# The gate's logits by four column groups and one adding product

**Profiler page.** One profiled execution on the slowest core, in us unless ns is written; L12 is line 12 of the kernel. 1 busy time (PEld: TensorE's weight loads), 2 busy tenths in 40 slices (PEclk: granted clock), 3 DMA queues, 4 the chain that ended last, 5 costly groups with the idle time before them and its releaser, 6 DMA issues.

```text
span 453.2 us, 8116 instructions
## 1 busy us (share of the span) xinstructions
PE 431.5 (95%) x3284; PEld 369.5 (82%) x3284; DVE 258.3 (57%) x558; ACT 219.8 (48%) x367; POOL 94.7 (21%) x91
## 2 busy tenths in 40 slices
PE   1999999999999999999999979999999999999993
PEld 1568878877788687899889779898897998998972
DVE  3778984378553878872653732836437146255370
ACT  4777666444354432354643714737337155354470
POOL 1089832132001000052100460030300300201001
PEclk9999999999999999999999989999999999999998
DMA  7875180000000009994999999999897696830000
GB/s 257 266 215 159 18 250 1 0 0 2 1 1 0 2 13 405 390 368 119 345 404 390 409 396 344 407 404 390 320 387 278 235 340 250 309 120 20 1 0 29
DMA packets 46303, 93.41 MB, mean 206 GB/s; under 512 B 3442, under 2 KB 3588, under 8 KB 46261
## 3 DMA queue, kind: packets, MB, share of 16 engines
q1 hardware_dynamic: 42679, 84.49, 51.9%
q0 software_dynamic: 2592, 6.47, 4.4%
q10 hardware_dynamic: 990, 1.84, 1.3%
HBM read 82.57 MB, written 10.99 MB: 206 GB/s over the span
## 4 chain that ended last, share of the span: by engine, by line
PE 94%; DMA 1%; issue 1%; DVE 1%; ACT 1%; POOL 0%; SPq 0%; ACTq 0%; POOLq 0%
PE ps_s L997 35%; PE ps_p L997 32%; PE ps_t L997 23%; PE ps_t L1052 2%; DMA raw<-in_w_tok 1%; PE ps_t L1151 1%; PE ps_p L1206 1%; PE ps_t L1066 1%; DVE wout_lo L743 1%; ACT xt L581 0%; POOL out L563 0%; ACT wtok_hi L588 0%; ACT wout_hi L694 0%; DVE hm_lo L743 0%; DVE xTe L926 0%
## 5 line engine op out<-in xcount | busy, mean ns | idle before, releaser
L997 PE MATMUL ps_s<-xTe,ring 128*128 128x150 f32 x1024 | 136.4, 293 | 3.4 <-issue 2.7
L997 PEld LDWEIGHTS ps_s<-xTe,ring 128*128 128x128 f32 x1024 | 133.4, 191 | 6.0 <-issue 6.0
L743 DVE TENSOR_TENSOR wout_lo<-ring,wout_hi 128x512 fp32r<-128x512 f32 x128 | 84.3, 689 | 24.3 <-ACT wout_hi L694 23.9
L694 ACT ACTIVATE wout_hi<-ring 128x512 fp32r<-128x512 f32 x128 | 78.6, 626 | 9.5 <-PE ps_t L997 3.4
L704 ACT ACTIVATE hmT<-ps_s 128x600 f32<-128x600 f32 x32 | 21.5, 671 | 107.4 <-PE ps_s L997 107.4
L743 DVE TENSOR_TENSOR hm_lo<-hmT,hm_hi 128x512 fp32r<-128x512 f32 x32 | 22.1, 691 | 78.5 <-ACT hm_hi L698 78.5
L997 PE MATMUL ps_t<-wout_hi,hm_hi 128*128 128x512 f32 x128 | 51.7, 404 | 0.5 <-DVE wout_lo L743 0.5
L997 PE MATMUL ps_t<-wout_lo,hm_hi 128*128 128x512 f32 x128 | 50.0, 391 | 0.0
L997 PE MATMUL ps_t<-wout_hi,hm_lo 128*128 128x512 f32 x128 | 49.9, 390 | 0.0
L558 POOL DMA_INDIRECT out<-eorow,to_idx x8 | 8.1, 1015 | 147.3 <-DVE eorow L966 73.9
L997 PEld LDWEIGHTS ps_t<-wout_hi,hm_hi 128*128 128x128 f32 x128 | 24.0, 188 | 8.6 <-DVE wout_lo L743 3.4
(11 more groups left out here) (168 smaller groups left out, 715.9 us busy)
## 6 DMA issues: line engine op xcount, KB each, us to landing
ring<-in_wi SPq DMA_DIRECT2D x32, 1024.0 KB, 14.1
ring<-in_wout SPq DMA_DIRECT2D x32, 1024.0 KB, 14.2
xt<-in_x SPq DMA_DIRECT2D x8, 480.0 KB, 4.3
xs_rows<-vsb SPq DMA_DIRECT2D x8, 301.2 KB, 5.1
raw<-in_w_tok SPq DMA_DIRECT2D x4, 512.0 KB, 7.0
out<-h SPq DMA_DIRECT2D x8, 240.0 KB
h_rows<-h SPq DMA_DIRECT2D x8, 240.0 KB
xrow<-xs_rows ACTq DMA_DIRECT2D x6, 300.0 KB, 7.2
```

What stands on the lines that cost most here:

```text
L694: nc.scalar.activation(wouts[0][:, n % WB], ring[s][:, n % 4], ACT.Copy).then_inc(wo_hi, 1)
L743: return nc.vector.tensor_tensor(lo, src, hi.bitcast(F32), ALU.subtract)
L997: return nc.tensor.matmul(o, a, b, start=first, stop=last, **kw)
```

**Timings so far.**

| | us |
|---|---|
| runs of the kernel before | 453.81, 454.24, 456.70 |
| median | 454.24 |
| the profiled execution's own time | 454.98 |
| its span in the profile | 453.2 |
| TensorE busy | 431.5 (95%) |
| VectorE busy | 258.3 (57%) |
| ScalarE busy | 219.8 (48%) |
| GpSimd busy | 94.7 (21%) |

**Reference program.**

```python
h = tok(x)                                     # layer norm, 1024 -> 512, layer norm
h = h + attn(_layernorm(h))                    # 16 heads of 32 channels, elu + 1 features
tokens = _layernorm(h).reshape(-1, 512)
logits = tokens @ gate_weight.T                # (960, 8)
probs = softmax(logits); top1 = argmax(logits)
mask = one_hot(top1, 8)
ranks = cumsum(mask, axis=0) - 1               # kept where ranks < capacity
hmid = gelu(dispatch @ wi); eout = hmid @ wo
h = h + combine(eout, probs, ranks)
```

**Modification.** The centred gate weights stand padded with zeros from 8 to 32 columns, and each of the four channel blocks is multiplied into its own group of 32 PSUM partitions, with the turned rows moving. A new step `gate_part` (ScalarE) copies the 128x120 result to `gp`, and a new step `gate_sum` (TensorE) multiplies `gp`, stationary, with a 128x8 indicator matrix, which adds the four parts and turns them into 120x8. Readers of the logits take them from column 128 of the same bank. `tT_copy` waits for `gp_ps` in place of `g_ps`. Two tables in the constants are stored once instead of once per tile and broadcast when read. PLAN has new times for nearly all steps.

```diff
@@ PLAN (excerpt; nearly all other lines have new times too)
-    "dispatch": (201.06, 207.82, 208.81, 210.79, 211.78, 213.06, 214.05, 215.04,),
+    "dispatch": (198.12, 199.79, 205.73, 207.23, 208.56, 209.60, 210.93, 212.15,),
-    "gate": (163.68, 166.50, 172.02, 185.68, 193.23, 200.07, 202.22, 209.80,),
-    "gate_copy": (166.13, 169.97, 175.27, 188.34, 196.14, 201.46, 203.56, 212.63,),
+    "gate": (161.34, 168.15, 177.12, 182.08, 189.27, 197.00, 199.45, 206.89,),
+    "gate_copy": (165.10, 175.64, 180.80, 186.52, 193.71, 200.04, 201.56, 209.10,),
+    "gate_part": (162.58, 168.75, 178.36, 183.43, 190.17, 197.90, 200.05, 207.49,),
+    "gate_sum": (163.22, 175.09, 180.25, 184.16, 191.35, 199.16, 200.83, 208.27,),
-    "pick": (189.28, 204.40, 211.59,),
+    "pick": (187.46, 201.82, 209.34,),
-    "rank_last": (212.77,),
+    "rank_last": (210.64,),
-    "t_turn": (132.48, 157.52, 166.01, 179.08, 186.67, 197.01, 199.58, 207.33,),
+    "t_turn": (156.23, 160.85, 164.85, 170.23, 184.45, 194.97, 197.34, 205.24,),
@@ constants
-    c[:, CO_REV:CO_REV + NT * E] = np.tile(E - np.arange(E), NT)
-    c[:, CO_OFF:CO_OFF + NT * E] = np.tile(CAP * np.arange(E), NT)
+    c[:, CO_REV:CO_REV + E] = E - np.arange(E)
+    c[:, CO_OFF:CO_OFF + E] = CAP * np.arange(E)
+    c[:, CO_IND:CO_IND + E] = r[:, None] % DH == np.arange(E)[None]
@@ tiles
-        gsb = place("gsb", [P, KC, E])
+        gsb = place("gsb", [P, KC, DH])
+        gp = nc.alloc_sbuf_tensor_at("gp", [P, TT], F32, offset=ksum_at)
@@ GpSimd
+            nc.gpsimd.memset(gsb[:, :, E:DH], 0.0).then_inc(gate_clear, 1)
@@ ScalarE
+                elif step == "gate_part":
+                    act.wait_ge(gp_ps, i + 1)
+                    if i == 0:
+                        act.wait_ge(kq_rdy, 2 * KC)
+                    else:
+                        act.wait_ge(g_ps, i)
+                    nc.scalar.activation(gp[:], ps_p[:, bank["gate", i], 0:TT], ACT.Copy).then_inc(gp_sb, 1)
                 elif step == "tT_copy":
                     act.wait_ge(tT_ps, i + 1)
                     if i >= 1:
-                        act.wait_ge(g_ps, i)
+                        act.wait_ge(gp_ps, i)
@@ VectorE
                 elif step == "gate_copy":
                     dve.wait_ge(g_ps, i + 1)
-                    nc.vector.tensor_copy(logits[:, i], ps_p[0:TT, bank["gate", i], 0:E]).then_inc(lg_sb, 1)
+                    nc.vector.tensor_copy(logits[:, i], ps_p[0:TT, bank["gate", i], P:P + E]).then_inc(lg_sb, 1)
@@ TensorE
                 elif step == "gate":
...
+                    if i == 0:
+                        pe.wait_ge(gate_clear, 1)
+
                     for k in range(KC):
-                        ins = mm(ps_p[0:TT, bank[step, i], 0:E], t2T[:, k], gsb[:, k], k == 0, k == KC - 1)
-                    ins.then_inc(g_ps, 1)
+                        ins = mm(ps_p[DH * k:DH * (k + 1), bank[step, i], 0:TT], gsb[:, k], t2T[:, k], True, True)
+                    ins.then_inc(gp_ps, 1)
+                elif step == "gate_sum":
+
+                    pe.wait_ge(gp_sb, i + 1)
+                    mm(ps_p[0:TT, bank["gate", i], P:P + E], gp[:], cst[:, CO_IND:CO_IND + E], True, True).then_inc(g_ps, 1)
```

More of the change, by code:

```diff
@@ L57 @@
 PLAN = {
[L58 to L68, removed]
-    "bias": (13.10,),
[L70 to L75, removed]
-    "dispatch": (201.06, 207.82, 208.81, 210.79, 211.78, 213.06, 214.05, 215.04,),
@@ L77 @@
-    "embed": (17.14, 26.93, 33.96, 40.26, 46.56, 57.07, 90.95, 101.70,),
-    "embed_b": (22.69, 30.08, 37.47, 43.77, 49.79, 60.30, 93.76, 106.27,),
-    "gate": (163.68, 166.50, 172.02, 185.68, 193.23, 200.07, 202.22, 209.80,),
-    "gate_copy": (166.13, 169.97, 175.27, 188.34, 196.14, 201.46, 203.56, 212.63,),
[L81 to L92, removed]
+    "aT_hi": (48.22, 56.50, 59.76, 63.56, 105.73, 109.65, 111.70, 123.23,),
@@ new lines @@
+    "aT_lo": (49.90, 60.25, 60.97, 66.18, 108.59, 112.38, 115.20, 124.13,),
+    "a_norm": (40.36, 48.86, 57.43, 60.40, 76.27, 106.37, 108.96, 119.17,),
+    "a_rec": (39.27, 47.64, 56.61, 58.04, 70.01, 93.50, 108.17, 118.49,),
+    "a_root": (38.72, 46.66, 54.16, 57.14, 69.46, 91.65, 105.27, 117.94,),
+    "a_stats": (37.32, 45.21, 51.24, 55.47, 67.74, 71.48, 103.87, 116.54,),
+    "a_turn": (45.76, 55.29, 59.06, 62.29, 105.03, 108.26, 110.44, 122.53,),
+    "att_hi": (118.26, 127.56, 154.75, 163.48, 175.35, 182.34, 189.53, 197.26,),
@@ new lines @@
+    "att_lo": (119.16, 129.17, 155.65, 164.38, 176.25, 183.24, 190.64, 199.32,),
+    "attend": (116.46, 125.76, 152.95, 161.68, 173.55, 180.54, 187.73, 195.46,),
+    "bc": (103.69, 163.51,),
+    "bias": (13.10,),
+    "bias_add": (22.98,),
+    "bias_mid": (16.68,),
+    "bias_sum": (19.13,),
+    "den": (96.47, 156.72,),
+    "den_copy": (98.07, 158.32,),
+    "den_inv": (99.71, 159.29,),
+    "dispatch": (198.12, 199.79, 205.73, 207.23, 208.56, 209.60, 210.93, 212.15,),
+    "embed": (16.34, 24.68, 33.16, 39.46, 46.20, 56.27, 90.15, 100.90,),
@@ new lines @@
+    "embed_b": (21.89, 28.19, 36.67, 42.97, 49.35, 59.50, 92.96, 105.47,),
+    "gate": (161.34, 168.15, 177.12, 182.08, 189.27, 197.00, 199.45, 206.89,),
+    "gate_copy": (165.10, 175.64, 180.80, 186.52, 193.71, 200.04, 201.56, 209.10,),
+    "gate_mean": (55.73,),
+    "gate_mid": (57.75,),
+    "gate_part": (162.58, 168.75, 178.36, 183.43, 190.17, 197.90, 200.05, 207.49,),
+    "gate_sum": (163.22, 175.09, 180.25, 184.16, 191.35, 199.16, 200.83, 208.27,),
+    "gb": (30.98, 32.07,),
+    "gb_copy": (32.41, 33.42,),
@@ new lines @@
+    "h_affine": (34.37, 40.72, 48.29, 52.43, 60.00, 68.53, 100.92, 113.59,),
+    "h_norm": (28.80, 39.01, 44.75, 51.48, 58.12, 67.58, 99.97, 112.64,),
+    "h_rec": (28.12, 36.01, 44.07, 50.80, 55.05, 66.90, 99.29, 111.96,),
+    "h_root": (27.57, 34.11, 43.04, 50.25, 54.50, 64.65, 98.71, 111.41,),
+    "h_stats": (24.94, 31.24, 39.72, 48.06, 52.40, 62.55, 96.01, 109.31,),
+    "index": (197.88, 207.10, 212.33,),
+    "kq": (77.81, 82.33, 87.61, 92.89, 137.06, 142.98, 147.62, 152.90,),
+    "ksum": (74.75, 79.45, 84.73, 90.01, 134.78, 142.08, 144.74, 150.02,),
@@ L93 @@
     "mask": (
-        113.18, 113.88, 114.58, 115.28, 120.80, 121.50, 122.20, 122.90, 130.40, 131.10, 131.80, 132.50, 157.78,
-        158.95, 159.65, 160.35, 172.47, 173.17, 173.87, 174.57, 179.34, 180.04, 180.74, 181.44, 186.24, 186.94,
-        187.64, 188.58, 194.04, 194.74, 195.44, 196.38,
-    ),
-    "near": (192.46, 205.76, 212.89,),
-    "pick": (189.28, 204.40, 211.59,),
-    "place": (199.11, 208.10, 213.33,),
-    "project": (123.77, 151.45, 159.35, 167.49, 179.57, 187.16, 194.22, 203.21,),
@@ L102 @@
-    "q_div": (106.09, 106.81, 107.53, 108.25, 167.09, 167.81, 168.53, 169.25,),
+        111.15, 113.10, 113.80, 114.50, 120.00, 120.70, 121.40, 122.10, 131.94, 132.64, 133.34, 139.44, 156.49,
+        157.19, 157.89, 158.59, 170.49, 171.19, 171.89, 172.59, 177.38, 178.08, 178.78, 179.48, 184.42, 185.12,
+        185.82, 186.76, 191.61, 192.31, 193.01, 193.95,
+    ),
+    "near": (200.28, 203.70, 211.89,),
+    "pick": (187.46, 201.82, 209.34,),
+    "place": (196.53, 206.01, 211.19,),
+    "project": (122.97, 150.16, 158.06, 165.36, 177.46, 184.94, 191.64, 201.12,),
@@ L103 @@
+    "q_div": (105.29, 106.01, 106.73, 107.45, 165.34, 166.06, 166.78, 167.50,),
     "qk": (
-        69.11, 72.47, 75.11, 77.75, 80.39, 83.03, 85.67, 88.31, 129.84, 132.97, 135.61, 138.25, 140.89, 143.53,
-        146.17, 148.81,
+        68.31, 71.67, 74.31, 76.95, 79.59, 82.23, 84.87, 87.51, 127.30, 131.68, 134.32, 136.96, 139.60, 142.24,
+        144.88, 147.52,
     ),
     "qk_elu": (
-        74.81, 77.63, 79.76, 82.15, 84.79, 87.43, 90.07, 92.71, 135.54, 137.42, 140.01, 142.65, 145.29, 147.93,
@@ L109 @@
-        150.57, 153.21,
+        74.01, 76.83, 78.71, 81.35, 83.99, 86.63, 89.27, 91.91, 134.04, 136.08, 138.72, 141.36, 144.00, 146.64,
+        149.28, 151.92,
     ),
     "qk_exp": (
-        72.01, 75.83, 78.26, 80.65, 83.29, 85.93, 88.57, 91.21, 132.74, 135.92, 138.51, 141.15, 143.79, 146.43,
-        149.07, 151.71,
-    ),
-    "rank": (197.50, 206.64,),
-    "rank_base": (206.00,),
-    "rank_last": (212.77,),
-    "residual": (126.82, 154.50, 164.29, 170.63, 182.62, 190.62, 197.27, 206.26,),
@@ L126 @@
-    "v": (52.94, 63.53, 66.32, 98.91, 111.24, 114.47, 120.54, 173.01,),
-    "v_copy": (55.99, 66.58, 69.37, 101.96, 114.29, 117.52, 123.59, 176.06,),
-    "w_hi": (24.86, 29.00, 38.54, 44.31,),
+        71.21, 75.03, 77.21, 79.85, 82.49, 85.13, 87.77, 90.41, 130.20, 134.58, 137.22, 139.86, 142.50, 145.14,
+        147.78, 150.42,
+    ),
+    "rank": (194.43, 203.91,),
+    "rank_base": (204.60,),
+    "rank_last": (210.64,),
+    "residual": (126.02, 153.21, 162.53, 168.64, 181.04, 188.80, 194.69, 204.17,),
@@ new lines @@
+    "scores": (108.70, 118.00, 129.94, 154.49, 168.49, 175.38, 182.42, 189.61,),
+    "send": (203.96, 205.30, 206.64, 207.98, 209.36, 210.70, 212.04, 216.80,),
```

(64 more changed lines are left out.)

**After the run.** Slower: a run takes 2.0% more time than it did.

| | us |
|---|---|
| before, median of 5 runs | 455.15 |
| changed, median of 5 runs (462.17 to 466.47) | 465.09 |
| ratio changed to before, 95% interval | 1.0195 (1.0162 to 1.0228) |
| changed: the profiled execution's own time, its span | 462.17, 460.3 |
| TensorE busy in the profile, before and changed | 431.5, 431.9 |

The forecast was 451.3 us, within 1%. The profiled execution is the fastest of the changed kernel's five; its span is 7.1 us above the 453.2 us of before.

What follows compares the result with a forecast made beforehand. The prediction took TensorE to bound the kernel where the change acts and in the experts. From 454.2 us it subtracted 3.8 us saved at the gate and added 0.9 us of waits: 451.3 us, range 449.4 to 453.4.

Steps and rivals of the forecast that it cites:

- What the change saves or adds in TensorE's stream moves the end: Whole kernel: TensorE is busy 47.99 of 48.00 us from 140 us, then carries the experts, so its savings shift the end.
- 0.47 us per tile, 3.8 us in all: Gate on TensorE: old products 0.94 us, less 0.24 for the new and 0.23 for the adding product, over eight tiles.
- The estimate of 0.24 us: Gate's eight new records on TensorE, judged by the attend step of the same form, whose 32 records take 0.96 us.
- 0.9 us for all waits: Allowance for TensorE's waits, mainly ScalarE's copy between parts and sum, mostly covered; one or two tiles may show a wait.
- two dispatches fewer behind the last ranking: Behind the last ranking, fewer dispatches than before remain to cover ScalarE's copy; two dispatches take 2.29 us.
- The rest of the new order gives nothing: Remaining reordering moves work among engines while TensorE stays full, so it should give nothing.
- The strongest way to slower: ScalarE delivers each gate part late; TensorE waits 0.65 us per tile, 5.2 us in all, giving 455.6 us.

**Why the prediction was wrong.**

**The cause of the outcome.** The change made the kernel slower by 9.9 us from median to median (ratio 1.0195) through two things that have nothing to do with the gate's arithmetic, and both act in the third and the fifth expert, over 60 us behind the last gate. There TensorE has just jumped over skipped products, and a few records later it stops, with no semaphore to wait for ("issue").

First, the change lengthened TensorE's instruction stream by 33 instructions, and the stops come 17 records sooner. The kernel before, with nothing but 33 instructions added in TensorE's idle start, took 460.81 us, a ratio of 1.0096: its waits grew from 2.35 to 5.35 us and from 0.32 to 1.76 us. That the position of the code decides is shown by this; that TensorE then lacks code, and waits for a 16 KB packet of instructions that shares the DMA engines with the weight stream, is inferred from it and from the one such packet that passes during the wait.

Second, the change shortened the constants by 416 bytes and so moved the ring, the buffers that the experts' weights stream into, from byte 38400, a multiple of 512, to 96 above one. The kernel before, with nothing but its tiles moved by 32 or 64 bytes, took 459.18 and 459.42 us, ratios of 1.0074 and 1.0076, and with 32 bytes on another chip 460.18 us, 1.0088; its wait in the fifth expert was 2.61 us there, against 0.01 us without the move. The stream is 5% slower at the new address and no longer pauses at the fifth expert's start, and TensorE goes on later.

Together the two make 1.0096 x 1.0075 = 1.0172, within the interval of the 1.0195 (1.0162 to 1.0228). The traces agree: the first 64 records of the two experts, waits included, took 4.2 us more with the instructions alone, 4.2 us more with the 32 bytes alone, and 7.7 us more in the changed kernel. There the waits were 5.07 and 3.32 us, and the clock was at 1.2 GHz for longer behind them.

**"What the change saves or adds in TensorE's stream moves the end": this step failed.** It took TensorE's busy share for proof that the experts only follow. The part ahead of the experts did end 0.60 us earlier, but the experts held a wait of 2.35 us marked "issue" in the middle of a run of products, and that wait goes with how many instructions stand before it and, in the fifth expert, with how much the weight stream moves just then. The prediction counted TensorE's time, and not its instructions or the addresses behind a resized tile.

**"0.47 us per tile, 3.8 us in all": right in kind, too large.** In column groups the four products with 120 moving columns are cheap, 0.23 to 0.35 us. The estimate of 0.24 us came from the attend step, 32 records in a row; eight records alone, between products of other shapes, were mostly followed by the next step after 0.32 to 0.35 us. The old gate took 0.77 us at the cheap places, not always 0.94. Measured: 6.8 us before and 4.4 now, 2.4 us saved. In one and the same order and placement, the new gate brought TensorE to the experts 1.89 us earlier than the old one (201.84 against 203.73 us), in one trace of each; two traces of the unchanged kernel differ by 0.75 us at this point.

**"0.9 us for all waits": right in size, partly elsewhere.** ScalarE's copy took 0.27 us where 0.3 was estimated. TensorE's idle time from 140 us to the experts' first product grew from 0.62 to 1.51 us, so by 0.9 us. Of it 0.3 us are two waits for ScalarE's copy and 0.34 us one for VectorE among the gates; the wait for VectorE's last step ahead of the experts grew from 0.61 to 0.86 us. The prediction counted two dispatches fewer behind the last ranking; it was one, 16 records in place of 24.

**"The rest of the new order gives nothing": a small miss, if it is one.** The changed kernel reached 149.3 us of its trace 0.08 us late and with one turning of rows fewer done (0.56 us), so the new order seems to lose some 0.6 us ahead of the gate. Saved 2.4, lost 0.9 and 0.6 leaves 0.9 us, where the two traces differ by 0.60 us at the experts' start; differences as small as this are within what two executions show.

**"The strongest way to slower" named a wait for ScalarE of 0.65 us per tile.** TensorE waited for that copy in two of the eight tiles, for 0.3 us in all. The time came out above even that case, by another road.

**How the clock and the pages bear on it.** In the changed kernel the granted clock was 1.00 until TensorE had stood still, and then 0.50, so 1.2 GHz, from 264 to 270 us; the third expert's remaining 60 records took 10.01 us. The Trainium skill, page "TensorE: Matmul & The Clock Gate", Part 1 on the clock gate, says that an idle array falls to 1.2 GHz; the trace agrees, with 0.50 behind the wait of 5.07 us. The Trainium skill, page "Advanced Engine Details and Errata", section "ISA Cache", gives 16 KB or 256 instructions as the size of a cache line; the trace agrees on the 16 KB, with 31 instruction packets of 0.51 MB in all. For the addresses, the traces show 404 to 410 GB/s with the ring at 38400, the one multiple of 512 bytes that was tried, and 383 to 388 at 32, 64, 96 and 128 bytes above a multiple, from 232 to 240 and 249 to 260 us; one chip showed both. The Trainium skill, page "DMA: Bandwidth & Descriptors", section "How a descriptor splits into AXI transactions", says that a transaction that reads must start at a multiple of 256 bytes, so that a descriptor that starts elsewhere begins with one from the boundary below it and fetches bytes that it doesn't use. Here it was the written side that moved; the lower rate would fit such a rule, but no run here shows it. Whether 256 or 512 is the grid wasn't tried.

**What stays open.** With the ring at its old address the changed kernel took 461.54 us, and with 24 more instructions besides 459.12 (their intervals overlap), still 1.0063 times the kernel before, though in its profiled execution the two spans were only 1.3 us apart (454.5 and 453.2). In all four kernels with the new gate the profiled execution was the fastest one, and the others mostly show a lower mean clock (0.977 to 0.981 against 0.983 in the changed kernel). Longer waits with more time at 1.2 GHz would do this, but there is no trace of those executions. Why TensorE stops behind just two of the five branches that jump is open too. No position of the code at which both waits vanish was found, so what the gate's new form is worth by itself is shown only up to the start of the experts.

**What to carry to other kernels.**

A change to a long, unrolled program moves code and data for everything behind it. Before a gain of a few us is put down to the change, look in the trace for idle time marked "issue" in the middle of a run, compare after how many records it starts, and test it with the old kernel plus dummy instructions. After a tile has changed its size, see that the tiles that large transfers write start at the same remainder of 512 bytes as before; where the DMA engines are full in both traces, the GB/s of the same stretch tell at once. And before a difference of under 1 us between two traces is explained, compare two traces of one kernel.

**What the hardware did that I had not expected.**

- Behind a branch over 64 products TensorE stood, by all signs without code, for up to 5.35 us while the DMA engines moved about 400 GB/s. In the third expert TensorE went on 5.2 to 6.1 us after the first product behind the branch, whether it had stopped after 4 or after 21 records; in the fifth after 2.8 to 5.8 us. With 24 more instructions in the changed kernel it stopped right at the branch's target, for 2.90 and 1.24 us.
- No stop was seen behind products that weren't skipped. A jump alone doesn't make a stop either: in the kernel before five branches jump, and only those ahead of the third and the fifth expert have one behind them. Its sixth expert runs its leftover rows, and the seventh follows without a break, as the chain of waits shows:

```profile
371.01 14.77 PE ps_t L997 x176
385.78 8.38 PE ps_s L997 x64
```

- A shift of 32 bytes in the transfers' destination cost 5% of the DMA rate (405 to 383 GB/s on one chip) and 0.7 to 0.9% of the kernel's time, and 64, 96 and 128 bytes cost as much rate as 32. On that chip most of the time was lost in the fifth expert, whose stop lasted 2.61 us in place of 0.01 and left TensorE at the low clock.
